# Rows split, stored and shifted tile by tile, and mixing matrices made from f16 halves of attention and kernels

## The diff under test

Operand halves of the attention (`attT`) and of the kernels (`mixw16`, `mixbk16`) are made in slots 20 to 22 by ACT (high) and DVE (low), the kernels' halves in the order i, o in which the product reads them; the mixing matrices and the mixed biases are then made in three f16 passes instead of one f32 product. Rows of groups 2 and later are split, stored and shifted by tile, in slots 3 to 6 instead of all in slot 3. In the opening the shifted copies of tiles 1 and 3 are started from ACT's queue, those of tiles 0 and 2 from SP's. The warming products number 5 instead of 8 before the first convolution, and none instead of 8 behind the last; the first two hidden blocks are computed on the columns of tiles 0 to 2 first and on those of tile 3 when that is there.

```diff
-WARM_BEFORE, WARM_BEHIND = 8, 8
+WARM_BEFORE = 5
...
+KERNELS_AT = (20, 21, 22)
...
+        def shifted_copies(eng, m):
+            dst, done, _ = shifted_rows(m)
+            for s in range(2):
+                v = h.xpad[s].rearrange("(m j c) d -> m c j d", j=JB, c=C)[m]
+                for k in range(SHIFTS):
+                    at = (SHIFTS * s + k) * C
+                    eng.dma_start(dst[at:at + C, :, 0:XW - k], v[:, :, k:XW]).then_inc(done, 16)
...
+            def store(n, t):
+                sp.wait_ge(s_xl, GT * (n - 1) + t + 1)
                 for s in range(2):
+                    sp.dma_start(rows(h.xpad[s], n)[:, t, :], xs[s][:, t, :]).then_inc(s_xp[t], 16)
+
+            def shift(n, t):
+                sp.wait_ge(s_xp[t], 32 * n)
+                shift_tile(n, t)
 
             def shifted(n):
-
-                sp.wait_ge(s_xl, n - 1)
-                for s in range(2):
-                    sp.dma_start(rows(h.xpad[s], n), xs[s][:, :, :]).then_inc(s_xpad, 16)
-                sp.wait_ge(s_xpad, 32 * (n - 1))
-                for t in range(GT):
-                    shift_tile(n, t)
+                store(n, 0)
+                store(n, 1)
+                shift(n, 0)
+                store(n, 2)
+                shift(n, 1)
+                store(n, 3)
+                shift(n, 2)
+                shift(n, 3)
...
-            store_low(0)
-            store_low(1)
-            store_low(2)
+            for t in range(GT):
+                store_low(t)
             shift_first(0)
-            store_low(3)
-            shift_first(1)
+            shift_first(2)
             piece(0)
-            shift_first(2)
-            shift_first(3)
             piece(1)
...
+                if slot in KERNELS_AT:
+                    at = kernel_rows(slot - KERNELS_AT[0])
+                    act.wait_ge(s_mixin, 16 * 6)
+                    nc.scalar.copy(h.mixbk16[0][at, :], h.mixbk[at, :])
+                    nc.scalar.copy(h.mixw16[0][at, :].rearrange("k (i o) -> k o i", i=C),
+                                   h.mixw[at, :].rearrange("k (o i) -> k o i", i=C)).then_inc(s_kh, 1)
...
             conv_high()
+            for t in (1, 3):
+                act.wait_ge(s_xp0[t], 32)
+                shifted_copies(act, t)
             act.wait_ge(s_ctx, 1)
...
-                    if f == SPLIT_AT and n > 0:
-                        split(n + 1)
+                    if SPLIT_AT <= f < SPLIT_AT + GT and n > 0:
+                        split(n + 1, f - SPLIT_AT)
...
+                if slot in KERNELS_AT:
+                    l = slot - KERNELS_AT[0]
+                    at = kernel_rows(l)
+                    dve.wait_ge(s_kh, l + 1)
+                    nc.vector.tensor_tensor(h.mixbk16[1][at, :], h.mixbk[at, :], h.mixbk16[0][at, :], ALU.subtract)
+                    nc.vector.tensor_tensor(h.mixw16[1][at, :].rearrange("k (i o) -> k i o", i=C),
+                                            h.mixw[at, :].rearrange("k (o i) -> k i o", i=C),
+                                            h.mixw16[0][at, :].rearrange("k (i o) -> k i o", i=C), ALU.subtract
+                                            ).then_inc(s_kl, 1)
...
                     full(dve, "attT")
-                    nc.vector.tensor_copy(h.attT[0:3 * C, :], aux[0:3 * C, 0:P]).then_inc(s_free, 1)
+                    nc.vector.tensor_copy(h.attT[0][0:3 * C, :], aux[0:3 * C, 0:P]).then_inc(s_ath, 1)
+                    dve.wait_ge(s_ath, 1)
+                    nc.vector.tensor_tensor(h.attT[1][0:3 * C, :], aux[0:3 * C, 0:P], h.attT[0][0:3 * C, :], ALU.subtract
+                                            ).then_inc(s_free, 1)
...
-                    pe.wait_ge(s_mixin, 16 * 6)
-                    w = h.mixw[at, :].rearrange("k (o i) -> k i o", i=C)
+                    at = kernel_rows(l)
+                    pe.wait_ge(s_kl, l + 1)
                     for g in range(2):
-                        ins = matmul(mix_area(g), h.attT[at, :], w[:, 16 * g:16 * g + 16, :])
+                        ins = passes(mix_area(g), [([v[at, :] for v in h.attT],
+                                                    [v[at, 512 * g:512 * g + 512] for v in h.mixw16])])
...
             cond(0, 3)
-            keep_busy(WARM_BEHIND)
+
+            def hidden0(n, f, cols):
+
+                return passes(hid_bank[f % 2][:, cols], [([w[:, kc, f * P:(f + 1) * P] for w in h.w1],
+                                                         [t[:, n % 2, kc, cols] for t in cT]) for kc in range(KD)])
+
+            pe.wait_ge(s_wl, 1)
+            for done, cols in ((GT - 1, slice(0, (GT - 1) * P)), (GT, slice((GT - 1) * P, GR))):
+                pe.wait_ge(s_cl, done)
+                for f in range(2):
+                    ins = hidden0(0, f, cols)
+                    if done == GT:
+                        ins.then_inc(s_hid0, 1)
...
                     if m > 1:
                         pe.wait_ge(s_act0, m - 1)
-                    if m < 2 * PIECES // 2:
-                        pe.wait_ge(s_wl, f // 2 * 2 + 1)
-                    passes(hid_bank[f % 2][:, :], [([w[:, kc, f * P:(f + 1) * P] for w in h.w1], conds[kc])
-                                                   for kc in range(KD)]).then_inc(s_hid0, 1)
+                        if m < 2 * PIECES // 2:
+                            pe.wait_ge(s_wl, f // 2 * 2 + 1)
+                        hidden0(n, f, slice(0, GR)).then_inc(s_hid0, 1)
```

More of the change, by code:

```diff
@@ L223, in allocate @@
     h.att = b0.take("att", [P, 3, C], F32)
-    h.attT = b0.take("attT", [P, P], F32)
+    h.attT = [b0.take(f"attT_{s}", [P, P], F16) for s in ("high", "low")]
     h.top = b0.take("att_top", [P, 3], F32)
@@ L230, in allocate @@
     h.mixedb = b0.take("mixed_bias", [P, 3, C], F32)
+    h.mixw16 = [b0.take(f"mix_weights_{s}", [P, C * C], F16) for s in ("high", "low")]
+    h.mixbk16 = [b0.take(f"mix_biases_{s}", [P, C], F16) for s in ("high", "low")]
     assert b0.at <= at + SLOTS * 4096
@@ L414, in layers @@
         s_xh0 = sem("s_xh0")
-        s_x1h, s_x1l = sem("s_x1h"), sem("s_x1l")
-        s_xp1 = [sem(f"s_xp1{t}") for t in range(GT)]
+        s_xp = [sem(f"s_xp{t}") for t in range(GT)]
         s_xp0 = [sem(f"s_xp0{t}") for t in range(GT)]
@@ L424, in layers @@
         s_mixld = [sem(f"s_mixld{p}") for p in range(2)]
-        s_xpad = sem("s_xpad")
         s_x3 = [sem(f"s_x3{p}") for p in range(2)]
@@ L435, in layers @@
         s_att, s_exp, s_dve = sem("s_att"), sem("s_exp"), sem("s_dve")
+        s_kh, s_kl, s_ath = sem("s_kh"), sem("s_kl"), sem("s_ath")
         s_mixout, s_biasout = sem("s_mixout"), sem("s_biasout")
@@ L498, in shifted_rows @@
             return x3[:, m % 2], s_x3[m % 2], 64 * (m // 2 + 1 if m < 2 else m // 2)
+        def shifted_copies(eng, m):
[5 more added lines that the diff above has]
+                    eng.dma_start(dst[at:at + C, :, 0:XW - k], v[:, :, k:XW]).then_inc(done, 16)
         def split_done(m):
-            return L0G + m - GT * L1G // 2 - GT if m >= GT * L0G + GT else L0G - 1
+            return m - GT + 1
         def conv_area(m):
@@ L524, in layers, with kernel_rows @@
         aux16 = aux[:, :].bitcast(BF16)
+        def kernel_rows(l):
+            return slice(C * l, C * l + HK)
         def mix_area(g):
@@ L580, in shift_tile @@
                     sp.wait_ge(s_cmm, m - 1 if m > GT + 1 else m - 3)
-                dst, done, _ = shifted_rows(m)
+                shifted_copies(sp, m)
+            def store(n, t):
+                sp.wait_ge(s_xl, GT * (n - 1) + t + 1)
                 for s in range(2):
[L583 to L586, removed]
+                    sp.dma_start(rows(h.xpad[s], n)[:, t, :], xs[s][:, t, :]).then_inc(s_xp[t], 16)
+            def shift(n, t):
+                sp.wait_ge(s_xp[t], 32 * n)
+                shift_tile(n, t)
             def shifted(n):
-                sp.wait_ge(s_xl, n - 1)
-                for s in range(2):
-                    sp.dma_start(rows(h.xpad[s], n), xs[s][:, :, :]).then_inc(s_xpad, 16)
-                sp.wait_ge(s_xpad, 32 * (n - 1))
-                for t in range(GT):
-                    shift_tile(n, t)
+                store(n, 0)
[6 more added lines that the diff above has]
+                shift(n, 3)
             first = rows(a["x"].rearrange("b c d -> (b c) d"), 0)
@@ L614, in shift_first @@
                 sp.wait_ge(s_xp0[t], 32)
-                shift_tile(0, t)
+                shifted_copies(sp, t)
             def store_low(t):
@@ L636, in _ @@
                 piece(p)
[L638 to L652, removed]
+            store(1, 0)
+            store(1, 1)
+            shift(1, 0)
+            store(1, 2)
+            shift(1, 1)
+            store(1, 3)
             for p in range(8, 14):
                 piece(p)
-            shift_second(2)
+            shift(1, 2)
             piece(14)
             piece(15)
-            shift_second(3)
+            shift(1, 3)
             sp.wait_ge(s_wl, PIECES)
```

(29 more changed lines are left out.)

## The computation

```
def _L0_cond_ref(x, c, weight, c_weight, bias):              # weight: 32 x 8 x 9 taps, 4 groups
    out = conv(x, weight, padding=4, groups=4)
    return out + einsum('nd,od->no', c, c_weight)[:, :, None] + bias[None, :, None]

def _L0_ffn_ref(input, inter_w, inter_b, output_w, output_b):       # 512 -> 2048 -> 512
    h = gelu(einsum('bsd,df->bsf', input, inter_w) + inter_b)
    return einsum('bsf,fd->bsd', h, output_w) + output_b

def _L1_cond_ref(x, embedding, W0, b0, W1, b1, W2, b2, weight, bias_k):    # L2 and L3 alike
    h = gelu(embedding @ W0 + b0); h = gelu(h @ W1 + b1)
    att = softmax(h @ W2 + b2)                               # 128 x 8
    agg_w = einsum('bk,koi->boi', att, weight[..., 0])       # one 32 x 32 matrix for each batch row
    return einsum('boi,bih->boh', agg_w, x) + (att @ bias_k)[:, :, None]

x = x + _L0_ffn_ref(_L0_cond_ref(x, cond_128, ...), ...)
x = x + _L1_ffn_ref(_L1_cond_ref(x, cond_128, ...), ...)     # and layers 2 and 3
```

## Where the time went without the edit

| what | value |
|---|---|
| median of 3 runs | 1587.31 us |
| lowest and highest | 1585.44, 1593.23 us |
| profiled execution, its own time | 1584.99 us |
| span of the profiled execution | 1583.0 us |
| PE busy | 1508.6 us (95%) |
| POOL, DVE, ACT busy | 727.6, 660.6, 531.3 us |
| mean granted clock of TensorE | 0.983 |
| chain that ended last | PE 85%, DVE 5%, ACT 4%, POOL 1% |

### Profiler output for the unedited kernel

One profiled execution on the slowest core, in us unless ns is written; L12 is line 12 of the kernel. 1 busy time (PEld: TensorE's weight loads), 2 busy tenths in 40 slices (PEclk: granted clock), 3 DMA queues, 4 the chain that ended last, 5 costly groups with the idle time before them and its releaser, 6 DMA issues.

```text
span 1583.0 us, 25827 instructions
## 1 busy us (share of the span) xinstructions
PE 1508.6 (95%) x10506; PEld 803.0 (51%) x10506; DVE 660.6 (42%) x1372; ACT 531.3 (34%) x913; POOL 727.6 (46%) x659
## 2 busy tenths in 40 slices
PE   6999999999999999999999999999999999998884
PEld 5554444545455454544444455455545555465652
DVE  4532123142412442521132336565463646556555
ACT  3332111231311111111142435464453646354643
POOL 2343223342343333424344447566575656564744
PEclk9999899999999999999999999999999999999996
DMA  9603105032130311306040001010101110000000
GB/s 260 183 17 110 58 14 147 15 94 66 40 102 11 114 29 69 82 31 200 1 111 1 18 1 33 24 41 16 42 24 41 33 41 16 16 22 17 14 21 27
DMA packets 107612, 87.09 MB, mean 55 GB/s; under 512 B 51152, under 2 KB 83520, under 8 KB 107495
## 3 DMA queue, kind: packets, MB, share of 16 engines
q1 hardware_dynamic: 100295, 82.47, 18.1%
q10 hardware_dynamic: 7200, 2.97, 0.7%
HBM read 57.08 MB, written 26.94 MB: 53 GB/s over the span
## 4 chain that ended last, share of the span: by engine, by line
PE 85%; DVE 5%; ACT 4%; POOL 1%; issue 1%; DMA 1%; SPq 1%; ACTq 0%; POOLq 0%; DVEq 0%
PE hidden_bank L1800 15%; PE outs_bank L1811 10%; PE outs_bank L1604 9%; PE outs_bank L1606 9%; PE outs_bank L1605 9%; PE hidden_bank L1604 7%; PE hidden_bank L1605 7%; PE hidden_bank L1606 7%; PE aux_bank L1639 4%; PE outs_bank L1897 2%; PE aux_bank L1604 2%; PE aux_bank L1606 1%; PE aux_bank L1605 1%; PE aux_bank L1598 1%; PE outs_bank L1883 1%
## 5 line engine op out<-in xcount | busy, mean ns | idle before, releaser
L1142 POOL TENSOR_TENSOR hidden_low<-hidden,hidden_high 128x512 f16<-128x512 f32 x128 | 153.8, 1202 | 482.2 <-DVE hidden_high L1577 482.2
L1018 ACT ACTIVATE hidden<-hidden_bank,b 128x512 f32<-128x512 f32 x128 | 88.0, 687 | 588.8 <-PE hidden_bank L1606 588.7
L1577 DVE CAST hidden_high<-hidden 128x512 f16<-128x512 f32 x128 | 57.9, 453 | 335.5 <-ACT hidden L1018 335.4
L1604 PE MATMUL hidden_bank<-condT_high,w_high 128*128 128x512 f16 x512 | 196.5, 384 | 0.0
L1605 PE MATMUL hidden_bank<-condT_low,w_high 128*128 128x512 f16 x512 | 196.4, 384 | 0.0
L1606 PE MATMUL hidden_bank<-condT_high,w_low 128*128 128x512 f16 x512 | 196.2, 383 | 0.0
L1604 PE MATMUL outs_bank<-w_high,hidden_high 128*128 128x512 f16 x512 | 194.3, 380 | 0.0
L1605 PE MATMUL outs_bank<-w_low,hidden_high 128*128 128x512 f16 x512 | 194.1, 379 | 0.0
L1606 PE MATMUL outs_bank<-w_high,hidden_low 128*128 128x512 f16 x512 | 194.0, 379 | 0.0
L1106 POOL TENSOR_TENSOR hidden_low<-hidden,hidden_high 128x512 f16<-128x512 f32 (+3 forms) x99 | 105.5, 1066 | 173.4 <-ACT hidden_high L952 173.3
L1800 PE MATMUL hidden_bank<-condT_high,oct_gate 128*128 128x512 f16 (+3 forms) x396 | 137.7, 356 | 8.4 <-ACT b_rows L939 7.4
(11 more groups left out here) (295 smaller groups left out, 2718.7 us busy)
## 6 DMA issues: line engine op xcount, KB each, us to landing
x_between<-x SPq DMA_DIRECT2D x8, 1024.0 KB, 4.3
x<-x_between SPq DMA_DIRECT2D x8, 1024.0 KB, 5.6
out<-x SPq DMA_DIRECT2D x32, 256.0 KB, 2.0
x<-in_x SPq DMA_DIRECT2D x7, 1024.0 KB, 5.4
row_bias<-cond_bias SPq DMA_DIRECT2D x22, 256.0 KB, 3.8
stage<-in_L_ffn_inter_w SPq DMA_DIRECT2D x8, 512.0 KB, 7.4
stage<-in_L_ffn_output_w SPq DMA_DIRECT2D x8, 512.0 KB, 7.4
x_shifted<-x_padded_high SPq DMA_DIRECT2D x30, 130.0 KB, 2.5
```

The lines of the kernel that those rows point to most:

```text
L1018: nc.scalar.activation(h32[:, f % 2, :], hid_bank[f % 2][:, :], ACT.Gelu_apprx_tanh, bias=h.b1[:, f:f + 1], scale=1.0 / WS).then_inc(s_act ...
L1142: nc.gpsimd.tensor_tensor(hid[1][:, f % 3, :], h32[:, f % 2, :], hid[0][:, f % 3, :], ALU.subtract).then_inc(s_hl0, 1)
L1604: nc.tensor.matmul(out_ap, left[0], right[0], start=start and k == 0, stop=False)
```

## Expected

The prediction took TensorE to bound the kernel, busy without a gap from about 33 us to past 300 us. Its terms, 7 + 6 + 4 = 17 us, took 1587 us to 1570 us, range 1564 to 1579 us.

## Timing with the edit

Run time went down by 0.94%.

| what | before | after |
|---|---|---|
| median | 1588.16 us (4 runs) | 1573.72 us (4 runs, 1572.96 to 1577.89) |
| ratio, 95% interval | | 0.9906 [0.9887, 0.9925] |
| profiled execution, its own time | 1584.99 us | 1577.89 us |
| span of the profiled execution | 1583.0 us | 1575.9 us |
| PE busy | 1508.6 us | 1500.9 us |

The kernel is 14.4 us faster by the medians, 14.9 us by the ratio, where 17 us was forecast. The profiled execution of after is the slowest of its four, so its span is only 7.1 us shorter. Sums of busy time do not show where the gain lies. A mark that both kernels pass in the same order does: the start of the GELU of each slot on ACT, read from the timelines of both. The last column is what the changed kernel has gained on the kernel before up to that slot.

A forecast was written before the change was run, and what follows sets the result against it.

The forecast's parts named there:

- The products themselves: Three mixing-matrix fills: six f16 passes, 1.3 us, replace four f32 records, 3.68 us, in each fill; saves 7 us.
- The clock that comes back: Over the 44 us holding the fills, the granted clock averages 0.85; of 6.6 us lost, 6 us expected back.
- The opening: Before the first hidden matmul: 3.4 us of early hidden-block work fits, second queue and fewer warming matmuls perhaps 1 us; 4 us.
- Rows split, stored and shifted by tile: Later groups: splitting, storing and shifting by tile meets no visible TensorE wait, so put at zero.
- The rival of the forecast: Mixing and opening: f16 passes on 8 rows still lower the clock, opening slows; 1587 us. Chances: within 0.5% 0.11, slower 0.03.

## Afterwards

### Why the prediction was right, and where it was wrong

The forecast was 1587 - 17 = 1570 us; 1573.7 us was measured, 14.4 us less than before and inside the range of 1564 to 1579 us. Its premise, that TensorE is busy without a gap from about 33 us to past 300 us, holds but for one wait of 0.5 us at 131.8 us. The main cause is the mixing part: the products for the mixing matrices of three layers, each of two f32 products with a contraction of 8, became f16 passes. It is worth 12.3 us. This is read from when the GELU of a slot starts (a slot is one hidden block of layer 0): between slots 21 and 32 the changed kernel gains 12.32 us on the kernel before, and with the old opening put back it gains 12.32 us too. With this part alone the kernel took 1575.9 us, ratio 0.9942 [0.9924, 0.9960], which is 6.3 to 12.1 us less; in its profiled execution the opening, though unchanged, came 3.3 us later than before and hid part of the gain. With only this part undone the kernel took 1585.9 us, ratio 0.9987 [0.9977, 0.9996].

*The products themselves, forecast at 7 us.* Right. The products of one layer took 3.62 us and take 1.40 us, three times 2.22 = 6.7 us.

*The clock that comes back, forecast at 6 us.* Right. The granted clock averaged 0.85 over the 44 us that hold the f32 products, with stretches at 0.50, 1.2 GHz; after the change it is 1.00. From slot 23, whose GELU starts ahead of the first of these products, to slot 33 the kernel gains 13.0 us, of which 6.7 us are the products and 6.3 us the clock. The forecast rested on the products being what goes ahead of each fall. With the f16 passes run three times over, windows of 4 us at 0.61 and 0.53 followed again, and 8.3 us were lost beyond the passes themselves. So what goes ahead of a fall is a run of products on 8 rows, in f32 or f16: it fell 2.8 us into the first run of 18 such passes, and not at all behind the change's 6, which are over in 1.4 us. The kernel before supports this: 16 f32 records of full height, 3.76 us in one piece in its opening, were followed by a clock of 1.00. The Trainium skill, TensorE: Matmul & The Clock Gate, section What's actually happening, says that the gate sets one of two clocks by how busy TensorE has lately been. The two levels agree with the trace. The falls here do not follow the recorded busy time, as the engine was recorded busy for all of the 4 us around each of them, and there the measurement decides.

*What the mixing part costs, not forecast.* 0.6 us. Between slots 21 and 22 the changed kernel loses 0.56 us, and every kernel that has the mixing part loses 0.5 to 0.6 us there, while the changed kernel without it loses none. ACT's high half of the kernels took 4.71 us for each layer, so DVE's steps behind it came late and the turn of the attention waited 0.4 us. With the 0.1 us that slot 23 adds, the part is worth 13.0 - 0.7 = 12.3 us.

*The opening, forecast at 4 us.* This step failed. It read "in that gap the first two hidden blocks can now run on three quarters of their columns", with some 3.4 us fitting, and "perhaps 1 us more" from the second queue and fewer warming products. (24 x 0.16 is 3.8 and not 3.9 us, and 29.2 to 32.46 us is a gap of 3.3 us; neither slip matters.) The first half of it is real, though smaller: from the end of the last convolution to the GELU of slot 3 took 16.5 to 16.9 us in three executions of the old opening and 13.7 to 15.2 us in four of the new. The other half has the wrong sign. The first convolution started at 16.5 to 17.3 us with the old and at 18.0 to 19.5 us with the new opening, behind a wait of 2.1 to 3.3 us for its copies, and the granted clock fell to 0.50 during convolutions in three of the four new ones, as in one of the three old. With the old opening put back into the changed kernel the time was 1572.4 us, against 1574.3 us for the changed kernel in the same series: the opening part gives nothing, and by the medians it costs 1.9 us. With only the order of the copies put back, the first convolution started at 16.1 us, but the third then waited 2.4 us and ran at 0.50, so the order moves the wait from one tile to another. That kernel took 1571.2 us, about 2.5 us less than the changed one by the medians, with intervals that overlap. What the fewer warming products add by themselves was not tried.

*Rows split, stored and shifted by tile, forecast at zero.* This step failed as well. "Meets no TensorE wait that I can see" overlooked one: the list of waits of the kernel before has 2.1 us on the shifted copies, which I took for a wait of the opening; a window of 630 to 660 us places it at the convolution in slot 102. In that group the split of all four tiles ended at 636.4 us and the first copies started at 641.1 us. By tile they start at 626.1 us and the wait is gone, in all six profiled executions with rows by tile, while both without it have the wait. It gives 2.25 us.

*The sum.* 12.3 + 2.25 + 0 = 14.6 us, against 14.4 us by the medians; the repeated changed kernel gave 13.7 us and the one with the old opening 15.5 us. The total was near because a term of 4 us that does not exist was partly made up by one of 2.25 us that was missed. That the profiled execution of after shows only 7.1 us has two reasons. Its opening was later by 2.8 us, within what executions of the same opening differ by. And behind layer 0 it took 802.98 us where the kernel before took 798.27 us, with the clock at 0.69 and 0.61 in stretches of 4 us that the kernel before had at 1.00. In this second part four kernels that start the opening's copies from one queue took 798.2 to 798.3 us, and four that start them from two queues took 800.4 to 803.0 us. That may be chance or a cost of the second queue. The times of otherwise changed kernels, a median of 1571.8 us in eight executions with one queue and of 1574.1 us in ten with two, point to such a cost of some 2 us; no run tested it, and how it would come about is open.

The rival of the forecast, f16 passes on 8 rows that still lower the clock, was right in its mechanism and not in its condition: 18 in a row brought the fall, the change's 6 did not.

### What to carry to other kernels

A short product with few contraction rows may cost more than its own duration: here each 3.6 us of them took another 2.1 us from what followed. Compare the distance of the matmuls just behind it with that just ahead. When a stretch is judged, follow one event that both kernels pass in the same order and subtract; spans of single executions differed here by 7 us where the medians differed by 14. Before an excess is called chance, sort the traces of all kernels by each part of the change. Place each wait in time before putting it down to a stage, since one line of a list of waits can stand for a stage that nobody looked at.

### What the runs showed of the hardware

- A stretch of 3.6 us of f32 matmuls with 8 contraction rows was followed by 1.2 GHz for 7 to 13 matmuls of 512 columns, 0.43 us apart instead of 0.22 us, although the profile has TensorE busy all the while. In f16 the fall came 2.8 us into the first stretch of 18 passes. Behind the 1.4 us stretches of the change no trace shows one.
- The same wait of 2.72 us was followed by a clock of 1.00 in one execution and 0.69 in another (means of 4 us). Behind layer 0 such differences of the clock added up to 4.7 us, with the same waits.
- ACT took 4.71 us to write 8 x 1024 f16 values in steps of 32 elements; DVE, which read the kernels in such steps and wrote in order, took 1.92 us for as many, and ACT took 1.01 us for the 128 x 1024 mixed values in order.
- The opening is not repeatable to better than 3 us under heavy transfer load: with the same instructions slot 3 started at 45.6, 46.2 and 48.9 us. The third convolution was broken by 0.6 to 2.3 us for which the profile shows no reason ("issue") in four of four executions with the copies on two queues and in one of four with one queue. What causes that break stays open. With the mixing part undone two convolutions of the opening took 4.43 and 3.19 us instead of 2.50 us at a granted clock of 1.00; that is open too.
